# Attention scores of two heads on the two row halves of the array, with one order list for each engine

## The edit

- The stack of a head now has 48 rows of terms, zero rows up to row 62, and two rows for the maxima: 62 rows are contracted for maxima, 64 for exponentials. Heads stand in pairs, one on partitions 0 to 63 and one on 64 to 127 (`x` is the half, `e` the pair). The keys of one batch element keep their place in all of its passes (`K_RING` 8).
- Maxima are units of two banks, one for each half, two units in flight (`M_RING`); an undivided reduction reads both banks in one instruction.
- The exponentials of tiles up to 256 wide take two heads in one instruction.
- `ps_misc` is gone. Every side job takes its turn in the three `ps_exp` banks (if ScalarE reads it) or in the two places of `ps_max` (if VectorE does).
- The maxima are split before their transpose, ScalarE copies the transposed rows, and a DMA moves them from SBUF to SBUF.
- A pass's output goes to DRAM whole, in one DMA, and its numerators and denominators are read back from there.
- The queries and keys of the first four passes are written into the stacks from SBUF, without DRAM; the zero rows are set once, at the start. The warm-up of 20 matmuls ahead of everything is replaced by 4 after the first transposes.
- W1 and W2 have a buffer of their own (before, they lay in two places of `k_stack`).
- Modulation and copies that VectorE did for some halves are done by ScalarE, and the norm and bias of the third half by GpSimd.
- The tables by step are replaced by one list of jobs for each engine; the last half and the tail are in these lists too.

The diff is cut to its core:

```diff
-LAG = 2
-RING = 3
+RING = 4
 O_RING = 3
-Q_RING = 6
-K_RING = 6
-WARM_UP = 20
-TERMS = 64
-MAX_K = TERMS + 32
-EXP_K = MAX_K + 2
+Q_RING = 8
+K_RING = 8
+M_RING = 2
+E_RING = 3
+TERMS = 48
+UNIT_AT = 62
+EXP_K = 64
 W_UNIT = 16.0
...
+def max_units(p):
+    c = pass_at(p)[1]
+    units = []
+    for t in range(HALF // P):
+        if c:
+            units += [(p, t, 0, HALF, (e,), False) for e in range(2)]
+        width = P * (t + 1)
+        units += [(p, t, c, width, e, True) for e in (((0, 1),) if width <= HALF // 2 else ((0,), (1,)))]
+    return units
+MAX_UNITS = [unit for p in range(PASSES) for unit in max_units(p)]
+MAX_END = [sum(len(max_units(i)) for i in range(p + 1)) for p in range(PASSES)]
+def exp_slots(n):
+    width = exp_step(n)[1]
+    if width <= HALF // 2:
+        return [(n, x, (0, 1), width) for x in range(2)]
+    return [(n, x, (e,), width) for e in range(2) for x in range(2)]
+EXP_SLOTS = [slot for n in range(STEPS) for slot in exp_slots(n)]
+EXP_END = [sum(len(exp_slots(i)) for i in range(n + 1)) for n in range(STEPS)]
...
+PE_ORDER = """
+aaGMMMvMvMMvMvrMmEEMMEqEMqMqqqENNqrVEMENEvvMEEMGMEEENNEEEVrMEVEMEEENqEMvqMVMrvENVEMEEMEEVENEVEEM
+VEEMPENNEPVMEEPMMPEEMVENEEaEVMrMEEVMaEEMVENEEVVEENVEENqMqEENVMEMEEVENEEVMEEqMqMEEVrEMEvMvaEMEVEE
+NEMqqMEEVEEMaVVEEMvMvEEMVEEMENvqvqMEMEqqEMENEVENEEVEMEEVrENEENEVENEEVEMEEMEVMEEqMqEEwEEwVEENwEEw
...
+TO_ACT = "EraqvcPTG"
+TO_DVE = "Mwfmbz"
...
+        q_stack = sb("q_stack", [P, Q_RING, 2, HALF], F16)
+        k_stack = sb("k_stack", [P, K_RING, 2, S], F16)
+        w12 = sb("w12", [P, 2, KT, D])
...
+        ps_max = ps("ps_max", [P, 2 * M_RING, HALF])
+        ps_exp = ps("ps_exp", [P, E_RING, HALF])
         ps_out = ps("ps_out", [P, HALF])
-        ps_misc = ps("ps_misc", [P, HALF])
+        def act_bank(job, item):
+            return ps_exp[:, ACT_SLOT[job, item] % E_RING, :]
+        def dve_bank(job, item):
+            return ps_max[:, 2 * (DVE_SLOT[job, item] % M_RING), :]
         def aT_bank(i):
...
+        def load_first(queue, p, m):
+            i = 2 * (p // 2) + m
+            queue.wait_ge(early_low, i + 1)
+            queue.wait_ge(early_third, i + 1)
+            if m:
+                queue.wait_ge(zeros_set, 1)
+            else:
+                queue.wait_ge(queries_zeroed, 1)
+            for e in range(2):
+                for x in range(2):
+                    rows = slice(64 * x, 64 * x + TERMS)
+                    dst = k_stack[rows, p, e, 0:HALF] if m else q_stack[rows, p, e, :]
+                    queue.dma_start(dst, first_parts[4 * (p % 2) + 2 * e + x:P:8, i]).then_inc(first_loaded[p], 16)
...
             def store_parts(i):
                 b, c, oh, m = chunk_at(i)
-                sp.wait_ge(early_low if i < EARLY_CHUNKS else qk_low, low_count(i))
-                rows = qk_dram[b, m, oh, :, :, HALF * c:HALF * c + HALF]
-                sp.dma_start(rows[0:2].rearrange("t p s -> p t s"), parts[:, i % 4]).then_inc(qk_stored[i % 4], 16)
-                if m == 1:
-                    sp.dma_start(rows[2], parts[:, i % 4, 0, :]).then_inc(qk_stored[i % 4], 16)
+                sp.wait_ge(qk_low, low_count(i))
+                rows = qk_dram[b, m, oh, :, :, :, HALF * c:HALF * c + HALF].rearrange("h d t s -> d h t s")
+                for term in range(3):
+                    sp.dma_start(rows[:, :, term], parts[:, i % 4, int(term == low_slot(m))]).then_inc(qk_stored[i % 4], 16)
...
+            def move_maxima(p):
+                sp.wait_ge(act_read, read_by_act("r", p))
+                for part in range(2):
+                    sp.dma_start(q_stack[UNIT_AT + part:P:64, p % Q_RING].rearrange("o e (t q) -> o (e t) q", t=HT),
+                                 nmax_rows[16 * part:16 * part + 16, p % 2, :]).then_inc(nmax_loaded[p % 2], 16)
...
             def move_output(p):
-                b, c, g = pass_at(p)
-                half = 2 * b + c
                 sp.wait_ge(o_copied, p + 1)
-                if p == 2:
-                    sp.wait_ge(gate_step, 3 * B)
-                sp.dma_start(den_dram[p], o_raw[16:P:32, p % O_RING, :]).then_inc(den_stored, 16)
-                move_numerators(p)
-                sp.wait_ge(den_stored, 16 * p + 16)
-                sp.dma_start(den_cols[:, p % 2, :], den_dram[p].rearrange("h (p c) -> (h p) c", c=16)
-                             ).then_inc(den_loaded, 16)
+                sp.dma_start(out_dram[p], o_raw[:, p % O_RING, :]).then_inc(o_stored[p % 2], 16)
+            def load_denominators(p):
+                sp.wait_ge(o_stored[p % 2], 16 * (p // 2) + 16)
...
+            def take_act_bank(job, item):
+                s = ACT_SLOT[job, item]
+                if s >= E_RING:
+                    pe.wait_ge(act_read, s - E_RING + 1)
+                else:
+                    pe.wait_ge(early_low, s + 1)
...
+            def scores_for_max(i, tiles):
+                p, t, half, width, evens, diagonal = MAX_UNITS[i]
                 b, c, g = pass_at(p)
-                t, half, width, _ = max_step(m)
-                if k == 0 and h == 0:
-                    pe.wait_ge(stack_loaded[4 * b + 2 * c + g // 2], 64)
-                    pe.wait_ge(zeros_set, 2 if p < 2 else 4)
-                    if b > 0:
-                        pe.wait_ge(rows_ready, 48)
-                at = 4 * m + h
-                if at >= 3:
-                    pe.wait_ge(smax_done, at - 2)
-                nc.tensor.matmul(ps_max[:, at % 3, 0:width], q_stack[0:MAX_K, p % Q_RING, h, P * t:P * t + P],
-                                 k_stack[0:MAX_K, (4 * b + g) % K_RING, h, HALF * half:HALF * half + width],
-                                 start=True, stop=True).then_inc(smax_ps, 1)
-            def maxima_of(n, place):
-                for at, (m, h) in zip(MAX_PLACES[len(MAX_AT[n])], MAX_AT[n]):
-                    if int(at) == place:
-                        scores_for_max(m, h)
-            def scores_for_exp(n, pair):
+                if i == 0 or MAX_UNITS[i - 1][0] != p:
+                    if p < FIRST_PASSES:
+                        pe.wait_ge(first_loaded[p], FIRST_LOADED)
+                    else:
+                        pe.wait_ge(stack_loaded[p // 2], 64)
+                take_dve_banks("M", i)
+                first = 2 * (DVE_SLOT["M", i] % M_RING)
+                for e in evens:
+                    at = width * e if len(evens) > 1 else 0
+                    for x in tiles:
+                        rows = rows_of(x, UNIT_AT)
+                        last = nc.tensor.matmul(ps_max[:, first + x, at:at + width],
+                                                q_stack[rows, p % Q_RING, e, P * t:P * t + P],
+                                                k_stack[rows, 4 * b + g, e, HALF * half:HALF * half + width],
+                                                start=True, stop=True)
+                        if e == evens[-1]:
+                            last.then_inc(smax_ps[x], 1)
+            def scores_for_exp(i):
+                n, x, evens, width = EXP_SLOTS[i]
                 p, k = STEP_AT[n]
                 b, c, g = pass_at(p)
-                j, width, _ = exp_step(n)
-                if k == 0 and pair == 0:
-                    pe.wait_ge(nmax_loaded[p % 2], 16 * (p // 2) + 16)
-                for h in (2 * pair, 2 * pair + 1):
-                    at = 4 * n + h
-                    if at == WIDE:
-                        pe.wait_ge(smax_done, 4 * STEPS)
-                    if at >= 3 and not WIDE <= at < WIDE + 2:
-                        pe.wait_ge(exp_done, at - 2 if at < WIDE else at - 4)
-                    nc.tensor.matmul(exp_bank(at)[:, 0:width],
-                                     k_stack[0:EXP_K, (4 * b + g) % K_RING, h, P * j:P * j + P],
-                                     q_stack[0:EXP_K, p % Q_RING, h, HALF - width:HALF],
-                                     start=True, stop=True).then_inc(sexp_ps, 1)
+                j = exp_step(n)[0]
+                if i == 0 or (k == 0 and EXP_SLOTS[i - 1][0] != n):
+                    pe.wait_ge(rows_ready[min(p // 4, 2)], 32)
+                    pe.wait_ge(nmax_loaded[p % 2], 32 * (p // 2) + 32)
+                take_act_bank("E", i)
+                rows = rows_of(x, EXP_K)
+                for e in evens:
+                    at = width * e if len(evens) > 1 else 0
+                    last = nc.tensor.matmul(act_bank("E", i)[:, at:at + width],
+                                            k_stack[rows, 4 * b + g, e, P * j:P * j + P],
+                                            q_stack[rows, p % Q_RING, e, HALF - width:HALF],
+                                            start=True, stop=True)
+                last.then_inc(sexp_ps[x], 1)
...
+            for job, item, piece in PE_JOBS:
+                if job == "M":
+                    scores_for_max(item, (0, 1))
+                elif job == "N":
+                    scores_for_max(item, (1, 0))
+                elif job == "E":
```

(122 more changed lines are left out.)

1132 lines of the change are left out of this document (536 added, 596 removed).

## What the kernel has to compute

```python
mod = (_silu(L0_c) @ L0_wmod).reshape(L0_c.shape[0], 6, 1, -1)
sa, ca, ga, sb, cb, gb = (mod[:, 0], mod[:, 1], mod[:, 2], mod[:, 3], mod[:, 4], mod[:, 5])
# ga, gb: moved away from zero to at least 0.25 in magnitude
h = _layernorm(x) * (1 + ca) + sa
# attention, with dk = 16
scores = jnp.einsum('bhqd,bhkd->bhqk', Q, K) / jnp.sqrt(jnp.float32(dk))
scores = jnp.where(causal, scores, NEG)
m = jnp.max(scores, axis=-1, keepdims=True)
e = jnp.exp(scores - m)
attn = e / jnp.sum(e, axis=-1, keepdims=True)
x = x + ga * (attn_times_V @ WO.T)
h = _layernorm(x) * (1 + cb) + sb
# feed forward without a nonlinearity, group g of 8
x = x + gb * ((h @ W1[g].T + b1[g]) @ W2[g].T + b2[g])
```

## Where the time went without the edit

| What | Value |
|---|---|
| Time, median of 3 runs | 350.37 us (350.35 to 352.71) |
| Span of the profiled execution, slowest core | 349.7 us |
| Spans of the 8 cores | 345.5 to 349.7 us |
| TensorE (PE) busy | 328.8 us, 94% |
| VectorE (DVE) busy | 270.1 us, 77% |
| ScalarE (ACT) busy | 204.7 us, 59% |
| GpSimd (POOL) busy | 119.7 us, 34% |
| Chain that ended last, by engine | PE 70%, DVE 15%, DMA 7%, issue 3% |
| L528, score matmuls for maxima, x384 | 116.0 us busy, mean 335 ns |
| L550, score matmuls for exponentials, x366 | 91.9 us busy, mean 328 ns |
| L853, exponentials, x366 | 158.0 us busy, idle before 83.6 us |
| L577, values, x768 | 79.6 us busy, mean 487 ns |

### One profiled run, no edit

The page is one execution under the profiler, slowest core; times in us unless marked ns, Lnnn a source line. Parts: engine busy times, 40 slices in busy tenths (PEclk is TensorE's granted clock), DMA queues, the critical chain, the costliest instruction groups (busy, mean ns, idle before and its releaser), DMA issues.

```text
span 349.7 us, 6497 instructions; the slowest of 8 cores (345.5 to 349.7 us)
## 1 busy us (share of the span) xinstructions
PE 328.8 (94%) x2126; PEld 153.7 (44%) x2126; DVE 270.1 (77%) x851; ACT 204.7 (59%) x469; POOL 119.7 (34%) x149
## 2 busy tenths in 40 slices
PE   7795999999999989999999999999999999999995
PEld 2683633455433424352354343454235433434553
DVE  2659899989997869959784877889987978662294
ACT  1122335743758648938766878646766677588400
POOL 1195213562534154314410424332375121042313
PEclk9698799999999989999999999999999999999999
DMA  5978924926323730006002264370110220000201
GB/s 146 259 239 191 208 64 124 237 86 138 81 68 107 150 88 16 10 20 138 11 10 81 78 148 102 78 146 14 43 26 16 76 76 19 5 19 20 75 2 61
DMA packets 34605, 30.39 MB, mean 87 GB/s; under 512 B 8784, under 2 KB 32048, under 8 KB 34572
## 3 DMA queue, kind: packets, MB, share of 16 engines
q1 hardware_dynamic: 34572, 29.98, 34.9%
HBM read 19.66 MB, written 7.72 MB: 78 GB/s over the span
## 4 chain that ended last, share of the span: by engine, by line
PE 70%; DVE 15%; DMA 7%; issue 3%; ACT 2%; POOL 2%; SPq 1%; DVEq 0%; POOLq 0%; ACTq 0%
PE ps_out L577 18%; PE ps_max L528 17%; PE ps_exp L550 13%; PE ps_misc L632 6%; DVE scratch L1003 4%; PE ps_misc L623 4%; DVE xa L1054 3%; DVE mx_low L1007 2%; DMA denominators<-o_raw 2%; PE ps_misc L746 2%; DMA xa<-in_x 2%; DMA nmax_parts<-nmax 2%; PE ps_misc L587 2%; PE ps_exp L618 1%; DVE stats L1039 1%
## 5 line engine op out<-in xcount | busy, mean ns | idle before, releaser
L853 ACT ACTIVATE probs<-ps_exp 128x512 f32<-128x512 f32 (+3 forms) x366 | 158.0, 494 | 83.6 <-PE ps_exp L550 82.6
L1003 DVE CUSTOM_DVE_ANT_0 scratch<-ps_max,causal 128x128 bf16<-128x128 f32 (+3 forms) x256 | 115.2, 484 | 21.9 <-PE ps_max L528 19.7
L528 PE MATMUL ps_max<-k_stack,q_stack 96*128 96x512 f16 (+3 forms) x384 | 116.0, 335 | 9.2 <-DVE mx L1003 4.3
L1007 DVE TENSOR_REDUCE mx_low<-ps_max 128x1 f32<-128x512 f32 x128 | 83.7, 683 | 14.8 <-PE ps_max L528 14.2
L550 PE MATMUL ps_exp<-q_stack,k_stack 98*128 98x512 f16 (+3 forms) x366 | 91.9, 328 | 0.5 <-ACT probs L853 0.2
L1278 POOL TENSOR_SCALAR_AFFINE_SELECT probs<-probs 128x512 f32<-128x512 f32 x64 | 41.4, 648 | 119.0 <-ACT probs L853 118.9
L577 PE MATMUL ps_out<-probs,v_ones 128*32 128x512 f32 (+3 forms) x768 | 79.6, 487 | 0.0
L528 PEld LDWEIGHTS ps_max<-k_stack,q_stack 96*128 96x128 f16 x384 | 36.7, 98 | 75.5 <-DVE mx L1003 29.6
L550 PEld LDWEIGHTS ps_exp<-q_stack,k_stack 98*128 98x128 f16 x366 | 34.2, 98 | 36.7 <-ACT probs L853 17.7
L1314 POOL TENSOR_TENSOR parts<-rest,parts 128x512 f16<-128x512 f32 x12 | 13.9, 1159 | 47.0 <-ACT parts L940 47.0
L577 PEld LDWEIGHTS ps_out<-probs,v_ones 128*32 128x32 f32 x768 | 15.9, 108 | 27.4 <-issue 13.5
(11 more groups left out here) (142 smaller groups left out, 317.6 us busy)
## 6 DMA issues: line engine op xcount, KB each, us to landing
qk_parts<-parts SPq DMA_DIRECT2D x16, 256.0 KB, 2.5
q_stack<-qk_parts SPq DMA_DIRECT2D x16, 256.0 KB, 4.9
k_stack<-qk_parts SPq DMA_DIRECT2D x16, 256.0 KB, 6.3
xa<-in_x SPq DMA_DIRECT2D x4, 512.0 KB, 6.4
k_stack<-in_w SPq DMA_DIRECT2D x2, 1024.0 KB, 10.5
xres<-in_x SPq DMA_DIRECT2D x4, 512.0 KB, 5.4
o_num<-o_raw SPq DMA_DIRECT2D x60, 32.0 KB, 2.0
o_rden<-reciprocals SPq DMA_DIRECT2D x60, 32.0 KB, 1.8
```

The lines of the kernel that those rows point to most:

```text
L528: nc.tensor.matmul(ps_max[:, at % 3, 0:width], q_stack[0:MAX_K, p % Q_RING, h, P * t:P * t + P], k_stack[0:MAX_K, (4 * b + g) % K_RING, h, ...
L853: nc.scalar.activation(probs[:, n % RING, h, 0:width], exp_bank(4 * n + h)[:, 0:width], ACT.Exp, scale=0.25).then_inc(exp_done, 1)
L1003: ins = nc.vector.tensor_tensor_reduce(scratch[:, bank, 0:width], ps_max[:, bank, 0:width], causal[:, HALF - width:HALF], 1.0, -3.0e38, AL ...
L1007: ins = nc.vector.tensor_reduce(mx_low[:, p % 2, h, t:t + 1], ps_max[:, bank, :], AX_X, ALU.max)
```

## Expected

TensorE and VectorE together were taken to bound the middle, VectorE after the change. 350.4 us less 33 (middle) and 5 (start), plus 3 (shared banks), less a few (fuller ScalarE tail) gave about 312 us, range 298 to 332.

## Timing with the edit

Run time went down by 12.4%.

The changed kernel takes 307.69 us (median, 306.57 to 309.12), the kernel before in the same comparison 351.38 us. The ratio is 0.8765, with a 95% interval from 0.8726 to 0.8804.

A forecast was written before the change was run, and what follows sets the result against it.

The forecast's parts named there:

- The main cause: Score matmuls on TensorE: both heads of a pair stream at once on the array's two halves, freeing 62 of 328.8 us.
- 62 us off TensorE: Maxima and exponentials stream about 62 us each, 124 us in all; streaming both heads at once removes 62 us.
- That moves the bound to VectorE: With 62 of TensorE's 328.8 us gone, VectorE becomes the bound, keeping about 255 of its 270.1 us.
- 15 us off VectorE and about half of its idle time: Between 60 and 300 us, 15 us less work and half of 40 us idle shorten the stretch by 30 to 35 us.
- 9 us from reductions over two banks: On VectorE, 128 reductions become 64 of twice the width, which removes about 9 us.
- The 140 ns: VectorE time of a reduction instruction beside its columns, drawn from 136 ns between 384 and 512 columns.
- 5 us at the start: Ahead of the first maxima, removed zeroing and the direct load of the first stacks should give 5 us.
- the two causes given: For the start's 5 us: removed zeroing (four normalisations, 8.79 us, slowed beside GpSimd) and direct load of the first stacks.
- The tail hardly moves: At the kernel's end, exponentials and the last projections remain in order, so the time there hardly changes.
- a few: A few us taken off the forecast time for a fuller ScalarE tail.
- 3 us for the shared banks: Shared banks, three for all ScalarE work and two slots for VectorE, cost some 3 us.
- The strongest way to the other side: Halves don't stream together, TensorE keeps 328.8 us, fewer banks add stalls: about 356 us; chance of slower by over 1%: 0.08.

## Afterwards

### Why the prediction was right, and where its steps were not

It gave 312 us (298 to 332) and faster with 0.85; the kernel takes 307.69 us. "The middle" below is the stretch from the first score matmul for maxima to the last row maxima.

- **The main cause.** The prediction had it that the score matmuls of two heads would stream at once on the two halves of the array, and so free TensorE. That is the cause of the gain: with both heads read from the same half and nothing else changed, the kernel took 345.07 us, and the middle was 267.7 us (268.1 before, 229.3 after). Overlap alone is worth 37.4 of the 43.7 us. The page TensorEngine Tiling (Array Packing) of the Trainium skill, under Theoretical Speedup, gives up to twice the rate where at most 64 rows are contracted; here a pair of 512 columns occupies TensorE for 0.22 us, and two such matmuls took 0.43 us before, which is twice the rate.
- **62 us off TensorE.** It was 48.9 us of busy time (326.0 us with both heads on one half, 277.1 us with two). Mis-sized, since the prediction let every score matmul have a partner: by their start times and a column in each cycle of 2.4 GHz, two streamed at once for 51.5 us, and one alone for 19.8 us (an estimate). Of directly successive matmuls that are both 512 wide, 48 of 71 for exponentials and 66 of 89 for maxima start within 60 ns of each other; with both heads on one half none does. Of the 46 late ones, 29 belong to a pair whose first matmul already ran beside a score matmul of another job, so a late start of the second does not mean that TensorE streamed one alone.
- **A term left out.** The prediction gave the halves no price. Since the change, a step between scores and matmuls over the full array takes about 0.1 us more in both directions (medians for 512 columns: 317 ns instead of 219 from scores, 312 instead of 215 back to them). The middle has 99 such steps in the records, some 9 us of TensorE's time (an estimate, at 90 ns each). The run with both heads on one half shows the sign of it: TensorE was busy in the middle for 4.0 us more than before the change (265.8 against 261.8), though the scores stream as many columns. No run took these steps away.
- **"That moves the bound to VectorE."** This step failed. With the big reductions cut to half their columns VectorE had 30.4 us less to do in the middle, and the time fell by 1.3 us only, which is within the scatter. With TensorE lighter by 11.1 us of busy time (a third of the projections' products left out, and half of the columns of some value matmuls) it fell by 4.8 us, and with both by 9.0. The overlap took so much from TensorE that the two stand close together, with TensorE still first. The prediction read VectorE's high load before (37.51 of 40 us in one stretch) as a limit of its own, but before the change 33.9 us of its idle time (19.7 and 14.2) ended on a score matmul.
- **15 us off VectorE and about half of its idle time.** The middle lost 14.0 us of VectorE's work and 24.8 of its 41.5 us of idle time, 38.8 us instead of 30 to 35. The sum came close, partly by luck, since its first term is not a cause of its own: with the lighter work and without the overlap, the middle stayed at 267.7 us, and 30.4 us less of that work in the changed kernel gave only 1.3 us.
- **9 us from reductions over two banks.** Mis-sized: splitting them again adds 3.6 us of VectorE's busy time, 56 ns for an instruction, and the kernel takes 307.26 us, the same. The 140 ns came from the means of two widths and counted time in which one instruction overlaps the next.
- **5 us at the start.** The size was right: the first score matmul for maxima starts at 27.9 us instead of 33.6. Of the two causes given, the trace bears out the direct load of the first stacks: before, this matmul waited for keys that came through DRAM and landed at 33.32 us. The four normalisations did shrink, from 8.87 us beside GpSimd's memsets to 1.38 us with GpSimd idle, but that matmul did not wait for them; they held back the reading of the first row maxima, by some 1.4 us (an estimate). No run separates the two.
- **The tail hardly moves.** Right: 48.0 and 47.6 us. The prediction still took "a few" us off for it, and added 3 us for the shared banks; neither is seen in the time. They nearly cancel, and the missing 4 us are the middle's.
- **The strongest way to the other side** was that the pairs would not stream together, since each needs two free banks and ScalarE frees them singly. With both heads on one half nothing streams together, and the kernel took 345.1 us rather than 356 us: TensorE idles 1.9 us in that middle, so the fewer banks add no stalls there, and the earlier start stays. The condition itself came true in part. In the changed kernel 23 exponential matmuls 512 wide start over 60 ns behind their partner, and for 20 of them the weight load had waited until ScalarE freed a bank. What this cost wasn't tested.

### What to carry to other kernels

Where TensorE is full and a matmul contracts at most 64 rows, put two independent ones on the two row halves, with a bank each, and issue them back to back: a pair then costs what one did. Count the steps between such matmuls and those over the full array, for each cost some 0.1 us here. An engine that is busy for 93% of a stretch (VectorE, 212.6 of 229.3 us) can still be the follower; look at what ends its idle time, and relieve it alone before calling it the bound. Work taken off an engine that waits for another one only makes it wait longer, so it isn't a gain to be added to the waiting time saved.

### What the runs showed of the hardware

- The two matmuls of a pair that waits for nothing start 3 to 4 ns apart, and in the profile, which models their ends, each lasts as long as alone (0.38 us for 512 columns).
- From a score matmul of 512 columns to the first one for the values, which uses strips of 32 columns, TensorE takes 0.31 us, and from one pair of scores to the next 0.22 us (start to start). The page TensorEngine Tiling (Array Packing) of the Trainium skill, in Key Properties, says that a change of the tiling mode drains TensorE; the 0.09 us agree. In the records of the kernel before, where the scores contracted 96 or 98 rows, the same step has a median of 0.309 us, against 0.308 us after, so the halves made this step no dearer.
- They made another one dearer. From scores 512 wide to a matmul over the full array it was 219 ns from start to start before and is 317 ns (medians of 51 and 35 steps); from a float16 matmul 512 wide over the full array back to scores, 215 ns and 312 ns. With both heads on one half it is 306 ns and 312 ns, so it comes with the scores' half of the rows and not with the overlap.
- Four VectorE normalisations of 256 float32 columns took 8.87 us beside GpSimd's memsets. With GpSimd idle they took 1.38 us, after the change and also at another place of the kernel before. Two of the slow ones took 3.675 us each, and each ended 0.15 us behind a memset of 3.65 us that had started first. The page SBUF — State Buffer of the Trainium skill, in its list of terms, tells of a port pair that VectorE and GpSimd share, where one blocks the other for a whole instruction; these times agree with that.
